# Attention with sharp shifts: narrow products beside those over the other 64 rows, and the shift turned and added ahead of the first segment's maxima

**Profile.** How to read it: one execution, slowest core, us unless ns; L and a number is a source line. 1 busy time by engine, 2 the same in 40 slices (tenths; PEclk the granted TensorE clock), 3 DMA queues, 4 the chain that set the end, 5 groups by cost and what they waited for, 6 DMA issues and landing times.

```text
span 64.6 us, 1621 instructions; the slowest of 8 cores (63.8 to 64.6 us)
## 1 busy us (share of the span) xinstructions
PE 53.3 (82%) x440; PEld 29.3 (45%) x440; DVE 38.7 (60%) x106; ACT 26.0 (40%) x44; POOL 22.6 (35%) x78
## 2 busy tenths in 40 slices
PE   3989999998999989999999999998889669680000
PEld 1337844323546435545554645855545138470000
DVE  1988798288948398991689622006464624547830
ACT  0795651900739083754475486640200034300000
POOL 3964678205051304225022264576333100004030
PEclk9999999999999999999999999999999999999855
DMA  0592085256434224520000000000000000000002
GB/s 0 91 262 48 25 264 164 56 115 123 115 81 139 55 42 33 168 72 10 0 0 0 0 0 0 10 0 0 0 0 5 0 0 10 0 0 5 0 0 81
DMA packets 5005, 3.19 MB, mean 49 GB/s; under 512 B 1465, under 2 KB 4772, under 8 KB 4996
## 3 DMA queue, kind: packets, MB, share of 16 engines
q1 hardware_dynamic: 4244, 2.69, 17.0%
q10 hardware_dynamic: 752, 0.39, 2.6%
HBM read 1.97 MB, written 0.92 MB: 45 GB/s over the span
## 4 chain that ended last, share of the span: by engine, by line
PE 73%; DVE 8%; issue 6%; DMA 5%; ACT 1%; POOL 1%; DVEq 1%; ACTq 0%; POOLq 0%
PE first_b L745 5%; PE narrow L793 5%; DMA xT_wk<-in_xw 5%; PE out_b L802 5%; PE wide L783 4%; PE second L731 4%; PE spare L761 3%; PE second L733 3%; PE first_b L749 3%; PE spare L832 2%; PE first_b L802 2%; PE second L802 2%; PE wide L668 2%; PE second L649 2%; PE wide L779 2%
## 5 line engine op out<-in xcount | busy, mean ns | idle before, releaser
L505 DVE TENSOR_REDUCE nmax<-second 128x2 f32<-128x1024 f32 x8 | 9.8, 1224 | 6.1 <-PE second L733 4.4
L418 ACT ACTIVATE probs<-wide 128x1024 f32<-128x1024 f32 x8 | 8.2, 1025 | 7.7 <-PE wide L783 7.7
L315 POOL TENSOR_SCALAR nparts<-nmax 128x4 bf16<-128x4 f32 x8 | 1.7, 208 | 15.3 <-DVE nmax L509 15.3
L354 POOL TENSOR_TENSOR rstd<-mv,minus_half 128x2 f32<-128x2 f32 x3 | 2.1, 700 | 11.3 <-DVE mv L567 11.3
L509 DVE TENSOR_REDUCE nmax<-first_b 128x2 f32<-128x512 f32 x8 | 5.4, 681 | 0.0
L425 ACT ACTIVATE probs<-narrow 128x512 f32<-128x512 f32 x8 | 4.8, 597 | 0.2
L745 PE MATMUL first_b<-k_rows,q_rows 64*128 64x256 bf16 x16 | 4.4, 278 | 0.3
L793 PE MATMUL narrow<-q_rows,k_rows 64*128 64x256 bf16 x16 | 4.5, 279 | 0.1
L514 DVE TENSOR_TENSOR q_rows<-spare,q_rows 128x256 bf16<-128x256 f32 x8 | 3.3, 414 | 1.8 <-PE spare L761 1.8
L832 PE MATMUL spare<-ks,identb 128*128 128x512 bf16 x16 | 4.3, 380 | 0.0
L644 PE MATMUL spare<-const-bfloat16-1.0 128*128 128x512 bf16 x7 | 3.1, 624 | 1.1 <-PEq L1053 1.1
(11 more groups left out here) (200 smaller groups left out, 117.2 us busy)
## 6 DMA issues: line engine op xcount, KB each, us to landing
k_scratch<-ks SPq DMA_DIRECT2D x3, 128.0 KB, 1.9
k_rows<-k_scratch SPq DMA_DIRECT2D x12, 32.0 KB
w<-in_w SPq DMA_DIRECT2D x2, 144.0 KB
xT_wk<-in_xw SPq DMA_DIRECT2D x1, 192.0 KB, 3.3
q_scratch<-qs SPq DMA_DIRECT2D x1, 192.0 KB, 2.2
q_rows<-q_scratch SPq DMA_DIRECT2D x2, 96.0 KB
xT_wk<-in_xw SPq DMA_DIRECT2D x1, 128.0 KB, 3.4
q_scratch<-qs SPq DMA_DIRECT2D x1, 128.0 KB, 1.9
```

The costliest lines, as they stand in the source:

```text
L418: act.activation(probs[:, h:h + 2, 0:512], wide[:, :, :], ACT.Exp, scale=scale).then_inc(s_wide, 1)
L505: dve.tensor_reduce(nmax[:, pair % 2, 1, :], second[:, :, :], AX.X, ALU.max, negate=True).then_inc(s_smax, 1)
```

**Starting point.**

| what | value |
|---|---|
| time, median of 3 runs | 66.04 us (65.97 to 66.21) |
| the profiled execution's own time, its span on the slowest core | 66.2 us, 64.6 us |
| TensorE (PE) busy | 53.3 us, 82% of the span |
| VectorE (DVE), ScalarE (ACT), GpSimd (POOL) busy | 38.7, 26.0, 22.6 us |
| the chain that ended last, share by engine | PE 73%, DVE 8%, issue 6%, DMA 5%, others 1% or less |
| maxima of `second` (L505), of `first_b` (L509), add of the shift (L514), mean | 1224, 681, 414 ns |
| exponentials of `wide` (L418), of `narrow` (L425), mean | 1025, 597 ns |
| weighing of the first two quads (L802) | 64 products, 3.0 us |

**Computes.**

```python
scores = jnp.einsum('bhqd,bhkd->bhqk', q, k) / math.sqrt(DK)
scores = jnp.where(causal[None, None, :, :], scores, -jnp.inf)
attn = jax.nn.softmax(scores, axis=-1)
out = jnp.einsum('bhqk,bhkd->bhqd', attn, v)
...
x = layernorm(x + out @ Wo + bo)
x = layernorm(x + ffn(x))    # ffn: mix, path gate, nine paths, its own norm
```

**Change tried.** In the step of pair p (two steps after its maxima), the `narrow` product of the second head now stands right behind `max_first(step, 0)` and ahead of the `wide` products, and that of the first head right behind `max_first(step, 1)`; so products over rows 0 to 63 and over rows 64 to 127, into different banks, are neighbours. The causal mask of `first_b` is a function of its own behind them. `shift_rows(step - 1)` moves ahead of `max_first(step, 1)`, and on VectorE `add_shift(step - 1)` stands ahead of `max_first(step)` in every step, where before only step 1 had it so.

```diff
@@ -151,7 +151,7 @@
         s_second_mm, s_first_mm, s_smax, s_fmax = sem("second_filled"), sem("first_filled"), sem("second_reduced"), sem("first_reduced")
         s_qhalo, s_hmm, s_hmax, s_hbias, s_hexp = sem("q_halo_ready"), sem("halo_scores"), sem("halo_max"), sem("halo_bias"), sem("halo_probs")
         s_hT_mm, s_hT, s_hout_mm, s_hsel, s_hind = sem("halo_turned"), sem("halo_turned_taken"), sem("halo_weighed"), sem("halo_own_taken"), sem("halo_indicator")
-        s_first_half, s_narrow_half = sem("first_filled_of_first_head"), sem("narrow_filled_of_first_head")
+        s_first_half, s_narrow_half = sem("first_filled_of_first_head"), sem("narrow_filled_of_second_head")
         s_parts, s_shift_mm, s_shift = sem("max_parts_ready"), sem("shift_rows_product"), sem("shift_rows_ready")
         s_wide_mm, s_narrow_mm, s_wide, s_narrow = sem("wide_filled"), sem("narrow_filled"), sem("wide_probs"), sem("narrow_probs")
         s_pv, s_o, s_oT, s_norm = sem("attention_out"), sem("attention_out_taken"), sem("attention_out_turned"), sem("attention_normalised")
@@ -527,12 +527,10 @@
                     normalise_heads((step - 7) // 2)
                 if step < PAIRS:
                     max_second(step)
-                if step == 1:
-                    add_shift(0)
+                if 0 <= step - 1 < PAIRS:
+                    add_shift(step - 1)
                 if step < PAIRS:
                     max_first(step)
-                if 1 <= step - 1 < PAIRS:
-                    add_shift(step - 1)
                 if step == 0:
                     dve.wait_ge(s_hmm, 1)
                     dve.tensor_reduce(hmax[:, :], halo_bank[0:2 * H, :], AX.X, ALU.max, negate=True).then_inc(s_hmax, 1)
@@ -744,11 +742,14 @@
                 r, at = head_rows(s), s * 2 * SEG
                 mm = pe.matmul(first_b[:, 0, at:at + 2 * SEG], q_rows[r, pair, seg(0)], k_rows[r, pair, 0:2 * SEG],
                                start=not s, stop=False, skip_group_check=True)
-                if s:
-                    both = first_b[:, 0, :].rearrange("r (s c) -> r s c", s=2)[:, :, SEG:]
-                    mm = pe.matmul(both, identb[:, :], mask_qk[:, :].unsqueeze(1).broadcast_to([128, 2, SEG]), start=False, stop=True,
-                                   skip_group_check=True)
-                mm.then_inc(s_first_mm if s else s_first_half, 1)
+                if not s:
+                    mm.then_inc(s_first_half, 1)
+
+            def mask_first():
+
+                both = first_b[:, 0, :].rearrange("r (s c) -> r s c", s=2)[:, :, SEG:]
+                pe.matmul(both, identb[:, :], mask_qk[:, :].unsqueeze(1).broadcast_to([128, 2, SEG]), start=False, stop=True,
+                          skip_group_check=True).then_inc(s_first_mm, 1)
 
             def shift_rows(pair):
 
@@ -762,6 +763,16 @@
                                    start=True, stop=True)
                 mm.then_inc(s_shift_mm, 1)
 
+            def narrow_fill(pair, s):
+
+                if not s:
+                    pe.wait_ge(s_narrow_half, pair + 1)
+                elif pair:
+                    pe.wait_ge(s_narrow, pair)
+                r, at = head_rows(s), s * OWNQ
+                mm = pe.matmul(narrow[:, 0, at:at + OWNQ], k_rows[r, pair, keys(BEFORE)], q_rows[r, pair, :], start=True, stop=True)
+                mm.then_inc(s_narrow_half if s else s_narrow_mm, 1)
+
             def wide_fill(pair):
 
                 if pair:
@@ -770,6 +781,7 @@
                     pe.wait_ge(s_ksel, SEL_PAIRS - 1)
                     pe.wait_ge(s_qsel, SEL_PAIRS - 1)
                 pe.wait_ge(s_shift, pair + 1)
+                narrow_fill(pair, 1)
                 for s in range(2):
                     r = head_rows(s)
                     pe.matmul(wide[:, s, 0:OWNQ], k_rows[r, pair, keys(FIRST)], q_rows[r, pair, :], start=True, stop=False)
@@ -782,16 +794,6 @@
                     causal = wide[:, s, :].rearrange("r (n c) -> r n c", n=2)[:, :, 0:SEG]
                     mm = pe.matmul(causal, identb[:, :], mask_kq[:, :].unsqueeze(1).broadcast_to([128, 2, SEG]), start=False, stop=True)
                 mm.then_inc(s_wide_mm, 1)
-
-            def narrow_fill(pair, s):
-
-                if s:
-                    pe.wait_ge(s_narrow_half, pair + 1)
-                elif pair:
-                    pe.wait_ge(s_narrow, pair)
-                r, at = head_rows(s), s * OWNQ
-                mm = pe.matmul(narrow[:, 0, at:at + OWNQ], k_rows[r, pair, keys(BEFORE)], q_rows[r, pair, :], start=True, stop=True)
-                mm.then_inc(s_narrow_mm if s else s_narrow_half, 1)
 
             def weigh(heads, slots, dst):
 
@@ -869,15 +871,16 @@
                     max_second(step)
                     max_first(step, 0)
                 if 0 <= p < PAIRS:
+
                     wide_fill(p)
+                if 0 <= step - 1 < PAIRS:
+                    shift_rows(step - 1)
                 if step < PAIRS:
                     max_first(step, 1)
                 if 0 <= p < PAIRS:
                     narrow_fill(p, 0)
-                if 0 <= step - 1 < PAIRS:
-                    shift_rows(step - 1)
-                if 0 <= p < PAIRS:
-                    narrow_fill(p, 1)
+                if step < PAIRS:
+                    mask_first()
                 if step == 0:
                     halo_scores()
                 if step == 1:
```

**Outcome.** The edit cost 5.7% of the run time.

| | before | after |
|---|---|---|
| time, median of 4 runs each | 66.12 us (65.97 to 66.33) | 69.90 us (69.51 to 70.43) |
| ratio to before | | 1.057 (95% interval 1.054 to 1.060) |
| profiled execution: time, span of the slowest core | 66.2, 64.6 us | 70.43, 68.9 us |
| granted clock by core, mean | 0.959 to 0.977 | 0.887 to 0.953 |
| first-segment maxima, step 1 to step 7, median of 8 cores | 18.56 us | 21.78 us |

The change makes the kernel 3.8 us slower. In some executions of several kernels here, of before too, one to three cores take 1 to 2 us longer than the rest; where that moves a median, I give spans or steps of single cores beside it.

The account below looks back on a forecast made before the run. TensorE was taken to bound the kernel where the change acts. Four ring steps of 3.29 us and two TensorE steps gave 20.46 us against 18.57, so 1.9 us more: 67.8 us, 8 times in 10 between 66.7 and 68.6.

Parts of the forecast that it names:

- the ring: Steps of the loop: the new order makes first-segment maxima wait for the previous pair's shift, itself split from the previous step's maxima; 3.29 us.
- the term for the step after the first weighing: One of two steps set by TensorE: estimated at 3.65 us, 1.5 us of weighing and about 2.15 of products.
- The ring takes 3.29 us per step: From maxima to next maxima: 2.44 us up to the turn, 0.43 to the mask, 0.42 to the maxima.
- The ring sets four steps and TensorE two: Maxima of step 1 to step 7: four steps of 3.29 us plus two set by TensorE, 20.46 us against 18.57 before.
- Behind step 7 little changes: The stretch after the loop's step 7: little change expected, no size given.
- 0.42 us off TensorE in each of six steps: Steps 2 to 7: wholly overlapped narrow products each save 0.21 us, 0.42 per step, about 2.5 us of TensorE's work.

**Why the prediction was wrong.**

I predicted 67.8 us (66.7 to 68.6), slower, and 69.9 us was measured. The direction and the ring were as forecast. What failed is that the sum had no term for TensorE's clock: the term for the step after the first weighing was mis-sized by it, and so was the stretch behind the loop on the slowest core.

The forecast itself stood 0.1 us below its own sum, 66.0 + 1.9 = 67.9 us, which changes nothing here.

The main cause of the measured outcome is a ring that the new order closes: first-segment maxima (VectorE), their split (GpSimd), the turn of the shift (TensorE), and, by VectorE's order or by TensorE's, the first-segment maxima of the next step. With both halves of the order put back and the narrow products still paired, the kernel took 66.63 us rather than 69.90, and the maxima of steps 3, 4 and 5 came 2.6 us apart rather than about 3.3.

Point by point:

- "The ring takes 3.29 us per step": it held. With the change all eight cores take 3.28 to 3.29 us from the maxima of step 2 to those of step 3; from step 3 to 4 it is 3.31 to 3.59 us, as some clocks are falling by then. With VectorE's order alone put back the ring ran through the mask in 3.31 us; with TensorE's turn alone put back it ran through the add in 3.17 us, where the rows of before had given 3.15.
- "The ring sets four steps and TensorE two, 20.46 us from the maxima of step 1 to those of step 7": it held for a TensorE at its high clock. With two unread products in the wait, which kept the clock at 2.4 GHz, these six steps took 20.40 us on the median core, and the kernel 67.91 us. That the sum is this close is in part luck, as its terms err both ways: the two TensorE steps took 3.54 and 3.52 us and not 3.65, and two of the four ring steps about 3.38 and not 3.29.
- The step that failed is the term "3.65 us: 1.5 us of weighing and about 2.15 of products" for the step after the first weighing. It took 4.35 to 4.96 us over the eight cores, 0.7 to 1.3 us more than forecast. The weighing of 32 products took 2.33 to 2.79 us in place of 1.51, because TensorE ran all or part of it at 1.2 GHz. I took durations of the kernel before, whose TensorE was hardly kept waiting there, for a kernel in which I had just argued that it would wait. With the clock held, that step took 3.52 us.
- "Behind step 7 little changes" failed on the slowest core of the profile: the clock fell again, the third weighing took 2.73 us, and the stretch behind the maxima of step 7 took 30.7 us rather than 29.1. On the other seven cores the third weighing took 1.51 and that stretch 29.0 to 29.1.
- "0.42 us off TensorE in each of six steps", 2.5 us of its work: the overlap is whole, narrow and neighbour start together, and with both halves of the order put back TensorE is busy for 50.8 us rather than 53.3. But the six steps gained only 0.87 us there (17.69 against 18.56 in the profiled runs): with less work of its own TensorE now waits, from step 3 to step 5, 0.24 us for the maxima of `second`, 0.20 us for those of `first_b` and twice 0.17 us for the exponentials of `narrow`.

Of the loss of 3.8 us, about 1.7 is left when the clock is held by added products (67.91 us, 1.026 of before) and about 2.0 goes with the clock (1.057 less 1.026, of 66.1 us). This loss of the clock hangs on the ring: the clock fell in the steps in which the ring makes TensorE wait, work put into these waits kept it up, and with both halves of the order put back all eight cores of the profiled run kept it through the first weighing. What decides that a given core loses it is not shown. With TensorE's turn alone put back TensorE waited 0.74 us at once on all eight cores and five of them kept the clock; with the whole change no wait ahead of the fall on the slowest core was over 0.47 us, and all eight lost it.

The Trainium skill, "TensorE: Matmul & The Clock Gate", section "A second HAM failure mode: psum-queue depth-cycling", tells of a kernel whose short idle gaps between groups of products made the clock go back and forth between its two levels. This trace agrees in this: the granted clock is 1.00 up to 25.40 us, 0.50 from 26.50 to 32.50 and 1.00 again from 38.00, and the waits that the profile shows in the steps ahead of the fall are 0.28 to 0.47 us each.

**What to carry to other kernels.**

Before an operation is moved ahead of another in an engine's program, follow what it waits for back through the other engines: if that ends at the operation it now stands ahead of, one step earlier, every link of the ring is paid in every step, and undoing it on one engine doesn't help while another holds the same order. Add up the ring from start to start, with the gaps between engines, and set it against the busiest engine's step. And when a change makes TensorE wait, price its later products at the lower clock too, or test with unread products in the wait: here they took 2.0 us off. A saving of work on the busiest engine comes through only until that engine waits for others: here 0.87 of 2.5 us.

**What the runs showed of the hardware.**

With the whole change the clock fell though no single wait of TensorE in the loop was over half a microsecond (on the slowest core 0.47 us was the longest ahead of the fall), and a core that had lost it kept 1.2 GHz through stretches in which TensorE was busy nearly throughout (26.50 to 29.70 us: 3.12 of 3.20). Eight cores with the same program lose it at different moments: with the whole change one core had 0.50 from 25.4 us on, and another 1.00 up to 29.7. Nor do all lose it: with VectorE's order alone put back, six of eight cores had a long first weighing, with TensorE's turn alone put back three, with the whole change all eight. The time is that of the slowest, so such a kernel pays for the core that fares worst.
